# Attention and FFN sandwich on eight cores: finer pieces at the start, between the halves, and at the end

### What is the reference?

```python
x = hidden                                     # [4, 8192, 1024] float32
n = layernorm(x)
q, k, v = (n @ Wq.T + bq) / 8, n @ Wk.T + bk, n @ Wv.T + bv     # 16 heads of 64
ctx = banded_softmax_attention(q, k, v)        # query i sees keys |i - j| <= 256
x = x + layernorm(ctx)
h = relu(layernorm(x) @ W1 + b1)               # 1024 -> 4096
x = x + layernorm(h @ W2 + b2)                 # 4096 -> 1024
```

### Which lines change?

The list of the prelude takes K and Q of the second chunk of group 0; TensorE waits for the identity alone. The residual addition of the norm ("ax") becomes two halves. Norm steps of the second FFN stage stand after other W1 blocks; those of the later stages are named by the blocks after which they stood. Loads of eight W1 pieces and four W2 pieces become four loads each. The very last output tile is computed, normalized and stored in two halves.

```diff
-            stats(6) + stats(7) + turned(1) + apply(2) + turned(2) + kq(1, 0))
+            stats(6) + stats(7) + turned(1) + apply(2) + halves(("k", 0, 1)) + turned(2) +
+            halves(("q", 0, 1)) + kq(1, 0))
-PREP = ("a0", "a1", "am", "ax", "b0", "b1", "bn", "st")
+PREP = ("a0", "a1", "am", "x0", "x1", "b0", "b1", "bn", "st")
+PREP_SLOT = (4, 6, 7, 8, 9, 10, 12, 13, 15)
...
-    ahead = kq(0, 1) + kq(1, 1) + kq(0, 2) + kq(1, 2)
+    ahead = kq(1, 1) + kq(0, 2) + kq(1, 2)
...
-            extra[s0 + 4 + (3 * i + 1) // 2].append((step, 0, k))
+            extra[s0 + PREP_SLOT[i]].append((step, 0, k))
...
     for s, piece in ((270, 6), (273, 7), (288, 4), (290, 5), (292, 0), (294, 2), (308, 1), (309, 3)):
-        extra[s].append(("w1", piece))
+        for quarter in range(4):
+            extra[s + quarter].append(("w1", piece, quarter))
     for s, piece in ((303, 0), (304, 2), (322, 1), (322, 3)):
-        extra[s].append(("w2l", piece))
+        for quarter in range(4):
+            extra[s + quarter].append(("w2l", piece, quarter))
...
+LAST = 4 * NST - 1
+NORM_A = ((16, 20, 25, 29), (4, 12, 20, 28))
+NORM_B = ((18, 23, 27, 31), (7, 15, 23, 31))
...
-            step_of, m = (i - len(H_EARLY), 5) if s == 0 else (i, 8)
-            if s + 1 < NST and step_of >= 0:
-                k, r = divmod(step_of, m)
-                if r == m // 2:
-                    order += [(step, s + 1, k) for step in PREP[:4]]
+            if s + 1 < NST:
+                if i in NORM_A[s > 0]:
+                    k = NORM_A[s > 0].index(i)
+                    order += [(step, s + 1, k) for step in PREP[:5]]
                     if k < 3 or s + 2 < NST:
                         order.append(("ld", s + 1 + (k + 1) // 4, (k + 1) % 4))
-                if r == m - 1:
-                    order += [(step, s + 1, k) for step in PREP[4:]]
+                if i in NORM_B[s > 0]:
+                    order += [(step, s + 1, NORM_B[s > 0].index(i)) for step in PREP[5:]]
...
     def tensor_program(pe):
-        pe.wait_ge(s_const, 16 * 3)
+        pe.wait_ge(s_id, 16)
...
+                if n == LAST:
+                    for eh in range(2):
+                        for ic in ics:
+                            mm = pe.matmul(ps_f[n % 2][:, 512 * eh:512 * eh + 512],
+                                           h_of(ic)[:, tt * 128:tt * 128 + 128],
+                                           w2_of(ic)[:, eh * 512:eh * 512 + 512],
+                                           start=(ic == 0), stop=(ic == 31))
+                        mm.then_inc(s_w, 1)
+                    continue
...
+                if n == LAST:
+                    for eh in range(2):
+                        half = slice(512 * eh, 512 * eh + 512)
+                        v.tensor_tensor(f[:, half], ps_f[n % 2][:, half], b2[:, half], op=ALU.add)._wait_ge(
+                            s_w, n + 1 + eh).then_inc(s_f0, 1)
+                        v.bn_stats(pst[:, 24 + 6 * eh:30 + 6 * eh], f[:, half])._wait_ge(
+                            s_f0, n + 1 + eh).then_inc(s_f1, 1)
+                    v.bn_aggr(pmv[:, 4:6], pst[:, 24:36])._wait_ge(s_f1, 2 * n + 2).then_inc(s_f2, 1)
+                    continue
...
+                if n == LAST:
+                    v.wait_ge(s_xo, 16 * (n + 1))
+                    for half in (slice(0, 512), slice(512, 1024)):
+                        v.scalar_tensor_tensor(f[:, half], f[:, half], prs[:, 2:3], xo[:, half],
+                                               op0=ALU.mult, op1=ALU.add).then_inc(s_f6, 1)
+                    continue
...
         load_kq(0)
-        for i in range(4):
-            g.wait_ge(s_xe[i], 16)
+        g.wait_ge(s_xe[1], 16)
         load_kq(1)
```

More of the change, by code:

```diff
@@ L317, in build_program @@
     sem = nc.alloc_semaphore
+    s_id = sem("ident_loaded")
     s_const = sem("const_loaded")
@@ L532, in tensor_program @@
                         pe.wait_ge(s_x2t, 64)
-                        pe.wait_ge(s_w1[ci // 4], 16)
+                        pe.wait_ge(s_w1[ci // 4], 64)
                     for e8 in range(4 * half, 4 * half + 4):
@@ L597, in tensor_program @@
                 ics = W2_FIRST if s == 0 else range(32)
+                if n == LAST:
[7 more added lines that the diff above has]
+                    continue
                 for i, ic in enumerate(ics):
                     if n == 0 and i % 4 == 0:
-                        pe.wait_ge(s_w2[ic // 4], 16)
+                        pe.wait_ge(s_w2[ic // 4], 64 if ic < 16 else 16)
                     for eh in range(2):
@@ L628, in prepare @@
                                        op0=ALU.mult, op1=ALU.mult)._wait_ge(s_p4, 2 * n + 1).then_inc(s_p5, 1)
-            elif kind == "ax":
-                v.wait_ge(s_x2[n % 2], 16 * (n // 2 + 1))
-                v.scalar_tensor_tensor(xt[:], cl[:], prs[:, 0:1], xt[:],
+            elif kind in ("x0", "x1"):
+                half = slice(0, 512) if kind == "x0" else slice(512, 1024)
+                if kind == "x0":
+                    v.wait_ge(s_x2[n % 2], 16 * (n // 2 + 1))
+                v.scalar_tensor_tensor(xt[:, half], cl[:, half], prs[:, 0:1], xt[:, half],
                                        op0=ALU.mult, op1=ALU.add)._wait_ge(s_p4, 2 * n + 1).then_inc(s_xa, 1)
             elif kind == "b0":
-                v.bn_stats(pst[:, 12:18], xt[:, 0:512])._wait_ge(s_xa, n + 1).then_inc(s_p1, 1)
+                v.bn_stats(pst[:, 12:18], xt[:, 0:512])._wait_ge(s_xa, 2 * n + 2).then_inc(s_p1, 1)
             elif kind == "b1":
-                v.bn_stats(pst[:, 18:24], xt[:, 512:1024])._wait_ge(s_xa, n + 1).then_inc(s_p1, 1)
+                v.bn_stats(pst[:, 18:24], xt[:, 512:1024])._wait_ge(s_xa, 2 * n + 2).then_inc(s_p1, 1)
                 v.bn_aggr(pmv[:, 2:4], pst[:, 12:24])._wait_ge(s_p1, 4 * n + 4).then_inc(s_p2, 1)
@@ L797, in scalar_program @@
                 if name == ("k", 0, 0):
-                    a.activation(bqs[:], bq[:], ACT.Copy, scale=0.125)._wait_ge(s_const, 16 * 3).then_inc(s_set, 1)
+                    a.activation(bqs[:], bq[:], ACT.Copy, scale=0.125)._wait_ge(s_const, 16 * 2).then_inc(s_set, 1)
                 if name == ("q", 0, 0):
@@ L837, in scalar_program @@
                 a.wait_ge(s_f5, 2 * n + 2)
+                if n == LAST:
+                    for eh in range(2):
+                        half = slice(512 * eh, 512 * eh + 512)
+                        a.activation(f_sb[n % 2][:, half], f_sb[n % 2][:, half], ACT.Identity,
+                                     bias=fnm[:, n % 2:n % 2 + 1])._wait_ge(s_f6, n + 1 + eh).then_inc(s_f7, 1)
+                    continue
                 a.activation(f_sb[n % 2][:], f_sb[n % 2][:], ACT.Identity, bias=fnm[:, n % 2:n % 2 + 1])._wait_ge(
@@ L885, in pool_program @@
                 g.wait_ge(s_pj, filled[w1_free[k]])
-                g.dma_start(w1[:, 4096 * k:4096 * k + 4096], w1b_d[k, :, :]).then_inc(s_w1[k], 16)
+                a = 1024 * it[2]
+                g.dma_start(w1[:, 4096 * k + a:4096 * k + a + 1024], w1b_d[k, :, a:a + 1024]).then_inc(s_w1[k], 16)
             elif it[0] == "w2l":
@@ L890, in pool_program @@
                 g.wait_ge(s_T, pair_no(w2_free[k], 4))
-                g.dma_start(w2a[:, 4096 * k:4096 * k + 4096], w2b_d[k, :, :]).then_inc(s_w2[k], 16)
+                a = 1024 * it[2]
+                g.dma_start(w2a[:, 4096 * k + a:4096 * k + a + 1024], w2b_d[k, :, a:a + 1024]).then_inc(s_w2[k], 16)
         for k in range(4, 8):
@@ L907, in sync_program @@
             load_x(t)
-        for dst, src in ((ident, ident_d), (bk, bk_d), (bq, bq_d)):
+        sp.dma_start(ident[:], ident_d[:, :]).then_inc(s_id, 16)
+        for dst, src in ((bk, bk_d), (bq, bq_d)):
             sp.dma_start(dst[:], src[:, :]).then_inc(s_const, 16)
@@ L930, in load @@
             if n >= 1:
-                sp.wait_ge(s_xa, n)
+                sp.wait_ge(s_xa, 2 * n)
             sp.dma_start(cl[:], ctx_d[128 * n:128 * n + 128, :]).then_inc(s_cl, 16)
@@ L935, in save @@
             n = prep_no(s, k)
-            sp.dma_start(x2_d[128 * n:128 * n + 128, :], x2[n % 2][:])._wait_ge(s_xa, n + 1).then_inc(s_xs[n % 2], 16)
+            sp.dma_start(x2_d[128 * n:128 * n + 128, :], x2[n % 2][:])._wait_ge(s_xa, 2 * n + 2).then_inc(s_xs[n % 2], 16)
         def turn(s, k):
@@ L994, in sync_program @@
                 n = 4 * s + it[2]
+                if n == LAST:
+                    for eh in range(2):
+                        half = slice(512 * eh, 512 * eh + 512)
+                        sp.dma_start(o_d[128 * n:128 * n + 128, half], f_sb[n % 2][:, half])._wait_ge(
+                            s_f7, n + 1 + eh).then_inc(s_out[n % 2], 16)
+                    continue
                 sp.dma_start(o_d[128 * n:128 * n + 128, :], f_sb[n % 2][:])._wait_ge(
                     s_f7, n + 1).then_inc(s_out[n % 2], 16)
-        for i in range(2):
-            sp.wait_ge(s_out[i], 16 * 2 * NST)
+        sp.wait_ge(s_out[0], 16 * 2 * NST)
```

(1 more changed line is left out.)

### Where does the old version spend its time?

One profiled execution on the slowest core, in us unless ns is written; L12 is line 12 of the kernel. 1 busy time (PEld: TensorE's weight loads), 2 busy tenths in 40 slices (PEclk: granted clock), 3 DMA queues, 4 the chain that ended last, 5 costly groups with the idle time before them and its releaser, 6 DMA issues.

```text
span 1673.0 us, 29181 instructions; the slowest of 8 cores (1670.7 to 1673.0 us)
## 1 busy us (share of the span) xinstructions
PE 1610.1 (96%) x11256; PEld 741.5 (44%) x11460; DVE 929.6 (56%) x1529; ACT 712.6 (43%) x1005; POOL 370.7 (22%) x486
## 2 busy tenths in 40 slices
PE   5999999999999999989999999999999999999997
PEld 3444444444444444444444444444444444444443
DVE  3666878777787878884535435345344353343223
ACT  4466676767676766676312213123032131231211
POOL 2233455555555544455000000000000000000000
PEclk9999999999999999999999999999999999999999
DMA  8543384857567522665843424434234243342102
GB/s 175 120 108 80 60 141 63 127 90 122 86 87 124 77 65 70 113 193 172 259 123 113 114 76 126 101 101 126 76 114 113 76 134 93 113 101 73 42 15 74
DMA packets 140338, 177.20 MB, mean 106 GB/s; under 512 B 69680, under 2 KB 102576, under 8 KB 137904
## 3 DMA queue, kind: packets, MB, share of 16 engines
q1 hardware_dynamic: 126096, 135.48, 30.9%
q0 software_dynamic: 14112, 39.85, 14.4%
HBM read 132.31 MB, written 67.11 MB: 119 GB/s over the span
## 4 chain that ended last, share of the span: by engine, by line
PE 89%; DVE 5%; ACT 3%; issue 2%; DMA 1%; SPq 0%; DVEq 0%; ACTq 0%
PE ps L602 26%; PE ps L583 24%; PE ps L564 12%; PE ps L555 6%; PE ps L520 5%; PE ps L458 5%; PE ps L492 4%; PE ps L503 3%; DVE neg_sb L675 2%; PE ps L535 1%; ACT pT_sb L791 1%; DMA cl_sb<-ctx 1%; PE ps L481 1%; ACT xn_sb L778 1%; DMA bq_sb<-bq 1%
## 5 line engine op out<-in xcount | busy, mean ns | idle before, releaser
L583 PE MATMUL ps<-x2T_sb,w_sb 128*128 128x512 bf16 x1912 | 422.5, 380 | 5.0 <-ACT hb_sb L831 2.9
L791 ACT ACTIVATE pT_sb<-ps 128x1024 bf16<-128x1024 f32 x320 | 327.4, 1023 | 169.5 <-PE ps L503 126.1
L876 POOL TENSOR_TENSOR pT_sb<-pT_sb,masks_sb 128x512 bf16<-128x512 bf16 (+1 forms) x320 | 308.4, 964 | 264.3 <-ACT pT_sb L791 263.7
L675 DVE TENSOR_REDUCE neg_sb<-ps 128x2 f32<-128x1024 f32 (+2 forms) x256 | 305.2, 1192 | 105.2 <-PE ps L458 104.5
L583 PEld LDWEIGHTS ps<-x2T_sb,w_sb 128*128 128x128 bf16 x1952 | 191.3, 98 | 235.0 <-ACT hb_sb L831 3.9
L602 PE MATMUL ps<-w2a_sb,hb_sb 128*128 128x512 bf16 x1006 | 225.3, 379 | 0.9
L728 DVE TENSOR_TENSOR f_sb<-ps,b_sb 128x1024 f32<-128x1024 f32 x32 | 39.2, 1224 | 300.8 <-PE ps L602 300.8
L602 PEld LDWEIGHTS ps<-w2a_sb,hb_sb 128*128 128x128 bf16 x1024 | 100.1, 98 | 120.9
L458 PE MATMUL ps<-kT_sb,qT_sb 64*128 64x128 bf16 (+3 forms) x1216 | 124.1, 278 | 13.7 <-DVE neg_sb L675 12.1
L555 PE MATMUL ps<-wv_sb,xnT_sb 128*128 128x512 bf16 x535 | 135.6, 380 | 0.7 <-issue 0.3
L564 PE MATMUL ps<-xnT_sb,wk_sb 128*128 128x512 bf16 (+1 forms) x518 | 128.9, 372 | 5.9 <-DVE xnT_sb L667 2.3
(11 more groups left out here) (80 smaller groups left out, 1385.1 us busy)
## 6 DMA issues: line engine op xcount, KB each, us to landing
x_sb<-x SPq DMA_DIRECT2D x62, 512.0 KB, 5.2
ctx<-cx_sb SPq DMA_DIRECT2D x64, 256.0 KB, 3.0
cl_sb<-ctx SPq DMA_DIRECT2D x32, 512.0 KB, 4.4
x<-x_sb SPq DMA_DIRECT2D x32, 512.0 KB, 5.3
xo_sb<-x SPq DMA_DIRECT2D x32, 512.0 KB, 4.1
o<-f_sb SPq DMA_DIRECT2D x32, 512.0 KB, 2.9
w1b<-w POOLq DMA_DIRECT2D x32, 256.0 KB, 5.3
w2b<-w POOLq DMA_DIRECT2D x32, 256.0 KB, 5.3
```

What stands on the lines that cost most here:

```text
L583: mm = pe.matmul(ps_h[n % 4], w1[:, ci * 1024 + e8 * 128:ci * 1024 + e8 * 128 + 128], x2T[:, e8 * 512:e8 * 512 + 512], start=(e8 == 0), st ...
L675: v.reduce_max(nb[:, 2 * p:2 * p + 2], ps_S.rearrange("p (h k) -> p h k", h=2)[:, :, 0:n], axis=AX, negate=True)._wait_ge(s_S, pair_no(u, ...
L791: a.activation(pT[u % 2][:, 1024 * p:1024 * p + 1024], ps_T, ACT.Exp)._wait_ge(s_T, pair_no(u, p)).then_inc(s_ex, 1)
L876: g.tensor_tensor(part, part, mask, op=ALU.mult)._wait_ge(s_ex, pair_no(u, p)).then_inc(s_mk, 1)
```

### How long did it take before?

| | before |
|---|---|
| time, median of 3 runs | 1674.74 us (1674.47 to 1681.96) |
| the profiled execution: its time, its span | 1674.66 us, 1673.0 us |
| spans of the eight cores | 1670.7 to 1673.0 us |
| busy: TensorE (PE), VectorE (DVE), ScalarE (ACT), GpSimd (POOL) | 1610.1, 929.6, 712.6, 370.7 us |
| TensorE busy from 120 to 1060 us | 913.26 of 940 us |
| TensorE busy from 815 to 820 and 820 to 825 us | 2.28 and 4.79 of 5 us |
| granted TensorE clock in these two, and from 825 to 830 us | 0.92, 0.74, 1.00 |
| share of the chain that ended last: PE, DVE, ACT | 89%, 5%, 3% |

### Did it help?

About level: a run takes 0.48% less time than it did.

The changed kernel takes 1668.34 us (median of ten runs) against 1675.75 us for the kernel before (ten runs beside it). The ratio is 0.9952, with a 95% interval of 0.9943 to 0.9961: 8.0 us less (6.5 to 9.6). A few disturbed runs, in which one die has a lower clock throughout, are left out of the ratio. The profiled execution took 1671.24 us; its slowest core spans 1669.7 us.

What follows compares the result with a forecast made beforehand. TensorE, busy 96% of the span, was taken as the bound, so only its gaps could be won: 2.5 (start) + 1 (first FFN stage) + 1.8 (end) + 0.5 (attention halves), about 6 us less, giving 1669 us, range 1663.5 to 1673.

Steps and rivals of the forecast that it cites:

- The start: Start of the kernel: earlier first matmul plus K and Q of chunk 1 moved into waits, about 2.5 us less in sum.
- The identity alone awaited, 0.7 us kept: Start: first matmul, no longer behind bq, begins some 1.7 us earlier; 0.7 us kept, as x tiles are still in flight.
- K and Q move into the waits, 2 us more: Start: K and Q of chunk 1, 1.0 us each, move into the 2.67 us wait and the gap behind it.
- The first FFN stage: TensorE's stall behind the late second context tile: expected to move by a block and shrink by only 1 us.
- the good case: First FFN stage: 4 us go instead of 1 us.
- the stall would move by a block: First FFN stage: norm after block 20, not 19, frees ScalarE's eviction of block 20; VectorE's of block 21 still waits.
- the load is asked for some 3 us later: First FFN stage: the late load holding VectorE is requested some 3 us later; the stall shrinks by only 1 us.
- The end: End of the kernel: half the addition, first statistics and half the last pass come under other work, 0.6 us each, 1.8 us.
- The third term: End: half of the 1.15 us last pass comes under other work, 0.6 us.
- Halves inside attention: Attention: halving the residual addition may give 0.5 us.
- quarters: Quartered weight loads: they touch stretches in which TensorE never waits, so nothing to win there.
- The ways in which it might have ended slower: Earlier K waits for weights before the last turns; 36 more GpSimd issues delay the masks: about 1678 us, slower chance 0.04.

### Why was the prediction right in total and where its terms were off?

The forecast was about 6 us less, 1669 us, within half a per cent of the kernel before; measured were 8.0 us less (ratio 0.9952, 0.9943 to 0.9961), 1668.34 us. Three of its four terms were in the right place, and the largest was too small. That 1669 lies so near to 1668.34 is in part luck: the forecast took its 6 us off 1674.74 us (three runs), and beside the changed kernel the kernel before took 1675.75.

**The start: forecast 2.5 us, measured 4.6 us at the first product with V (median of the eight cores). This is the main cause of the outcome:** the kernel before with only the start changed took 4.7 us less (3.0 to 6.4), the largest part of the whole. The forecast had two terms here.

- "The identity alone awaited, 0.7 us kept": right. With the two earlier gates alone (the identity alone awaited, weights asked for after two x tiles) the first product with V came 0.55 us earlier and the end 1.05 us. The last normalized tile of the prelude was ready at 25.2 to 25.5 us in all five kernels with these gates, at 25.96 and 26.18 in the two without. The first matmul itself came 0.9 us earlier there and 1.25 in the changed kernel, not 1.7: the forecast read core 4, on which it had started last of all (13.23 us, median 12.6).
- "K and Q move into the waits, 2 us more": the work itself was priced about rightly, at 1.0 us each; moved, it shortened the time from the first scores to the first product with V by 1.74 us on every core. The step that fell short is what the sum left out: what TensorE does after a wait. With eight matmuls in each of these two places that only repeat old work, and the real K and Q left where they were, the first product with V still came 2.2 us earlier than with the gates alone. The next K, eight 512-column matmuls, took 216 ns a matmul there and 420 ns with the gates alone (one core each; 215 to 252 and 402 to 427 over the eight): 512 columns in 216 and in 420 ns are the full 2.4 GHz and 1.2. That is 2.0 us between the last normalized tile and the first scores, 8.8 us with the gates alone and 6.8 with the repeated matmuls. With the real K and Q in their place it is 6.7 to 7.3 us, so 1.3 to 1.9 us less than the 8.6 before: this part of the gain comes from TensorE being kept at work ahead of group 1's K, and the forecast had put it at nothing.

The row to see this by was there before. On the slowest core group 1's first K took 427 ns a matmul, where 216 is usual:

```profile
29.15 3.19 PE L564 MATMUL ps<-xnT_sb,wk_sb 128*128 128x512 bf16 x7 [1.36 <-DVE xnT_sb L667]
```

The granted clock of such a window does not always show it. It reads 0.50 in that stretch on core 7 of the kernel before (first line), but 1.00 on its core 0 (second line), whose K took just as long, 420 ns a matmul:

```profile
29.00:31.00 2.00, 2.00 (x6) 0.66 (x5) 0.00 (x0) 0.00 (x0) 0.00 (x0) 0.50 1.12 173
29.00:31.00 2.00, 2.00 (x6) 0.66 (x5) 0.00 (x0) 0.00 (x0) 0.00 (x0) 1.00 1.03 147
```

So early in a run the duration of a matmul says more than that column. The Trainium skill (TensorE: Matmul & The Clock Gate, section "What's actually happening") has the rule: "the default state is throttled, and activity releases the throttle"; the run with the repeated matmuls agrees, 216 ns against 420. The Trainium skill warns on the same page, in "Seeing it yourself", not to trust the recorded clock events one by one, and these two cores agree with that.

**The first FFN stage: forecast 1 us (4 in the good case), measured 1.65 us in the changed kernel and 2.8 us with the norms' places changed alone**, from the first W1 block to the first W2 matmul, median of the eight cores. That the stall would move by a block, from ScalarE's eviction of block 20 to VectorE's of block 21, was right. Two things were not foreseen. The first is the step that fell short: that the load is asked for some 3 us later was to take back most of the gain, and it took back nothing. With the norms' places changed alone the second context tile was asked for 11.4 instead of 8.0 us after the first W1 block, and it came 17.8 to 20.55 us after that block on the eight cores (median 19.3), before 18.5 to 20.9 (19.8). The trace of the kernel before suggests what it stood behind. These are the queue of the weight loads (q0, GpSimd's) and that of the context tile and all other small transfers (q1, SP's) on core 4, packets, MB and share of the DMA engines, first from 806 to 810 us and then from 810 to 814:

```profile
q0 software_dynamic: 143, 1.05, 92.7%
q1 hardware_dynamic: 142, 0.07, 6.0%
...
q1 hardware_dynamic: 455, 1.20, 85.4%
q0 software_dynamic: 25, 0.07, 4.9%
```

At first both queues moved as many packets, but the weights' were 15 times as large; SP's queue got its share when the weights paused at about 810 us, and the tile landed at 816.28 us. No run changed the weight loads or the packets, so this is read from the trace and not tested.

The second is that the forecast read one core. Core 4 showed one stall of 2.72 us and then slow matmuls (16 in 5.31 us, 1.7 us more than 16 at 216 ns take), but cores 0 to 3 of the kernel before had two stalls each, 3.5 to 3.8 us together, and with the norms' places changed alone at most one is left on a core, of 2.2 us or less. On core 0 before, and with the norms' places alone (us in total, times, longest us):

```profile
PE ps L583 <- ACT hb_sb L831: 3.8, 2, 1.9
...
PE ps L587 <- DVE hb_sb L725: 0.8, 1, 0.8
```

Why the changed kernel gained less here than the norms' places alone is open. The tile came later in it (median 20.2 us after the first W1 block, 19.8 with the weight loads whole again), but the cores of one execution lie 2 to 4 us apart.

**The end: forecast 1.8 us, measured 2.0 us** from the first W2 matmul to the end, 838.1 to 836.1 us, alike on all cores. No run changed the end alone, but the five kernels with the old end all have 838.1 us and the two with the new one 836.1. On core 4 the addition gave 0.5 us and the statistics 0.6, as forecast. The third term, half of the last pass, was too large: from the last residual addition to the last store it is 2.2 us instead of 2.5. The rest, 0.6 us, is the last store, now half as large, which the forecast did not count (KB each, us to landing, before and changed):

```profile
o<-f_sb SPq DMA_DIRECT2D x1, 512.0 KB, 2.7
...
o<-f_sb SPq DMA_DIRECT2D x2, 256.0 KB, 2.1
```

**Halves inside attention: forecast 0.5 us; quarters: forecast as moving nothing.** From the first product with V to the first W1 block the kernel took 721.05 us before and 720.75 after, and 720.0 with the loads whole again; the kernels without halves lie between 720.25 and 721.45. So there is no measurable part for either. The ways in which it might have ended slower did not come about. The earlier K did wait for its weights, 0.3 to 1.25 us on the cores of the changed kernel, but the turns of the last tile began on every core 0.14 us after that tile was ready, as before. And GpSimd's busy time rose from 370.7 to 388.1 us without a cost.

**Median core and slowest core.** The landmarks add up to 8.95 us on the median core of the two profiled executions, more than the 8.0 us of the metric. But the slowest core is not what takes the difference: over the 16 executions of the kernel before that ran beside the experiments and 8 of the changed one, the span of the median core falls from 1671.6 to 1663.7 us, 7.9 us, and the slowest core lies on average 2.6 us above it before and 3.1 after. The same median gives 3.6 us for the start alone and 2.4 for the norms' places alone; with the 2.0 us of the end that makes 8.0, so nothing is left for halves and quarters.

In the profiled execution of the changed kernel core 1 is 7 us over the median. Its windows (us, TensorE busy, weight loads, VectorE, ScalarE, GpSimd, granted clock, DMA share, GB/s):

```profile
27.00:29.00 2.00, 2.00 (x15) 1.60 (x14) 1.13 (x2) 1.03 (x3) 0.00 (x0) 0.50 1.08 169
29.00:31.00 2.00, 2.00 (x7) 0.79 (x6) 0.00 (x0) 0.47 (x1) 0.00 (x0) 0.50 0.91 147
815.00:820.00 5.00, 0.18 (x1) 0.11 (x2) 3.90 (x8) 1.07 (x3) 0.00 (x0) 1.00 0.22 79
820.00:825.00 5.00, 5.00 (x17) 1.89 (x16) 3.03 (x7) 2.31 (x4) 0.00 (x0) 0.66 0.87 274
```

This core was at the half clock at 27 to 31 us all the same. Its turns of the second pair of tiles had waited 2.70 us (1.2 to 1.95 us on the other seven cores); the clock reads 0.50 from 23 us on, and the first scores came at 35.0 us where the other seven had 31.4 to 32.4. At 815 us it stood 4.83 us for the same late tile, and after it the clock fell again. It kept 1.8 us of the 9 (its span was 1671.5 us before). In two of the other executions cores 4 and 3 ended 2.7 and 3.1 us after the next core; in the rest the last two lie 0 to 2 us apart. Such losses are not new with the change: in the kernel before the slowest core ended up to 6.7 us over the median.

### What carries over to other kernels?

When work is moved into a wait of TensorE, price it twice: by its own time, and by what the matmuls behind the wait take, since here the second (1.3 to 2 us) was as large as the first (1.74 us); compare the mean time of like matmuls before and after each wait. A norm step that waits for a load holds every eviction that its engine has later in the list, so place it behind the evictions that TensorE needs next; here this paid 2.4 us although its load was then asked for 3.4 us later. Read stalls on all cores and not on the slowest alone: here the same late load shows as one long stall with slow matmuls behind it on one core and as two short ones on another. And take the median core over all executions beside the slowest one: in 16 executions of the kernel before its span lay between 1671.0 and 1672.7 us, while the slowest core was 0.4 to 6.7 us above it.

### What did the runs show of the hardware that was not expected?

Sixteen matmuls that do nothing useful made the kernel's start 2.2 us faster (product with V at 71.4 us against 73.6 us). A 512 KB load asked for 3.4 us later, in a stretch where the DMA engines were full (their share 0.92 to 1.03 from 795 to 815 us of the kernel before), was there no later: it took 6.4 to 9.1 us from issue to landing on the eight cores instead of 10.5 to 12.9. In that stretch the queue of the small loads moved as many packets as that of the weights (142 and 143 from 806 to 810 us on core 4) but a fifteenth of the bytes. And the granted clock of a window can read 1.00 while 512-column matmuls take over 400 ns each (core 0 of the kernel before, eight matmuls from 28.09 to 31.46 us).
